# First expert gate/up, a row gather and a residual store reordered at the seam between the shared FFN and the expert steps

## The edit

Four edits. TensorE: `expert_gate_up(0)` runs ahead of `down(2)` and waits for five of the six hidden halves (`h_ready` 5) in place of six; the wait for the last `shared_added` goes to the two first `expert_down`. GpSimd: `gather_rows(3)` is issued before the wait for the base stores in place of inside the loop's second round. ScalarE: of the three base stores the first stays, the second goes behind `gate(0)`, and the last goes behind `read_xsT(1)`, ahead of `read_hT(0)`; `scale_rows(1)` no longer stands behind the stores. VectorE: `expert_hidden(0)` runs ahead of the last `add_shared`.

```diff
@@ gpsimd
             pool.wait_ge(token_ready, 1)
-            for i in range(3):
+            for i in range(4):
                 gather_rows(i)
             pool.wait_ge(base_stored, 16 * B)
             gather_base(0)
             for i in range(NSTEP + 1):
-                if 3 <= i + 2 < NSTEP:
+                if 4 <= i + 2 < NSTEP:
                     gather_rows(i + 2)
@@ tensor, expert_down
                 pe.wait_ge(ehT_out, i + 1)
-                if not first2:
+                if first2:
+                    pe.wait_ge(shared_added, R)
+                else:
                     pe.wait_ge(ys_ready, i - 1)
@@ tensor
             transpose_rows(0, 0)
+            pe.wait_ge(h_ready, 2 * R - 1)
+            expert_gate_up(0, 0, 0)
             down(R - 1, (R - 1) % 2, False)
-            pe.wait_ge(h_ready, 2 * R)
-            expert_gate_up(0, 0, 0)
-            pe.wait_ge(shared_added, R)
             transpose_rows(1, 1)
             transpose_hidden(0)
@@ scalar
             scale_rows(0, 0, 0)
             read_xsT(0)
-            for g in range(NE, B):
+            store_base(NE)
+            scale_rows(1, 1, 0)
+            act.wait_ge(h_ready, 2 * R)
+            gate(0)
+            for g in range(NE + 1, B - 1):
                 store_base(g)
-            act.wait_ge(h_ready, 2 * R)
-            scale_rows(1, 1, 0)
-            gate(0)
             read_xsT(1)
+            store_base(B - 1)
             read_hT(0)
@@ vector
             add_shared(R - 2, (R - 2) % 2)
-            add_shared(R - 1, (R - 1) % 2)
 ...
             expert_hidden(0)
+            add_shared(R - 1, (R - 1) % 2)
             two_steps(0, True)
```

## What the kernel has to compute

```python
x = x + xattn(layernorm(x), ctx, ctx, mask)          # 77 context rows per batch
h = layernorm(x)
logits = h @ w_router.T                              # 16 experts, top 1
mask = one_hot(top_1(logits)); scores = sigmoid(logits) * mask
gate, up = split(einsum(scores.T * h, gate_up_proj)) # F = 512
expert_out = einsum(up * silu(gate), down_proj)
shared = silu(h @ w_gate.T) * (h @ w_up.T) @ w_down.T
x = x + shared + expert_out.sum(experts)
```

## Baseline

| | |
|---|---|
| median of 3 executions | 390.08 us (389.37 to 391.12) |
| the profiled execution's own time | 387.37 us |
| its span, first to last instruction | 385.7 us |
| TensorE matmul busy | 349.3 us, 91% of the span |
| VectorE, ScalarE, GpSimd busy | 191.4, 172.8, 159.6 us |
| DMA moved | 58.04 MB |
| seam between leftover FFN and expert steps | about 240 to 266 us of the span |

### Its profile

How to read it: one execution, slowest core, us unless ns; L and a number is a source line. 1 busy time by engine, 2 the same in 40 slices (tenths; PEclk the granted TensorE clock), 3 DMA queues, 4 the chain that set the end, 5 groups by cost and what they waited for, 6 DMA issues and landing times.

```text
span 385.7 us, 9343 instructions
## 1 busy us (share of the span) xinstructions
PE 349.3 (91%) x3068; PEld 224.6 (58%) x3068; DVE 191.4 (50%) x567; ACT 172.8 (45%) x472; POOL 159.6 (41%) x271
## 2 busy tenths in 40 slices
PE   3858898999999999998999999979998999999990
PEld 2545666777777777776776888433444344444440
DVE  2589899967958849767742761211212121212110
ACT  2278969665574655656642302222333333323320
POOL 6266656423522623423221011353464646474531
PEclk9999999999999999999999999998999999999996
DMA  7510102020089200000014999385457888698600
GB/s 216 216 45 3 45 9 64 14 59 2 28 280 397 103 0 27 27 18 12 27 38 144 401 262 406 108 301 215 127 195 270 265 309 276 226 315 316 218 14 21
DMA packets 23614, 58.04 MB, mean 151 GB/s; under 512 B 7307, under 2 KB 14493, under 8 KB 20128
## 3 DMA queue, kind: packets, MB, share of 16 engines
q1 hardware_dynamic: 16992, 50.16, 37.0%
q0 software_dynamic: 2880, 6.31, 4.9%
q10 hardware_dynamic: 3712, 1.22, 1.4%
HBM read 149.94 MB, written 6.82 MB: 406 GB/s over the span
## 4 chain that ended last, share of the span: by engine, by line
PE 31%; issue 27%; POOL 16%; DVE 14%; ACT 5%; DMA 4%; POOLq 1%; DVEq 0%; ACTq 0%
PE ps L668 8%; POOL xs L521 5%; POOL attT L529 5%; PE ps L674 5%; PE ps L595 4%; PE ps L610 3%; DMA rows<-score 3%; POOL pool_carrier L510 3%; POOL out L536 3%; PE ps L649 2%; DVE arena L1154 2%; PE ps L620 2%; ACT arena L962 2%; DVE den L1163 2%; PE ps L635 2%
## 5 line engine op out<-in xcount | busy, mean ns | idle before, releaser
L468 POOL TENSOR_TENSOR arena<-arena,rden 128x308 f32<-128x308 f32 x64 | 44.7, 700 | 93.9 <-DVE rden L1167 93.2
L962 ACT ACTIVATE arena<-arena,negtop 128x77 f32<-128x77 f32 x256 | 70.6, 350 | 19.2 <-DVE negtop L1159 19.2
L1383 DVE TENSOR_TENSOR act_g<-act_g,ps 128x512 f32<-128x512 f32 x20 | 13.7, 687 | 88.1 <-PE ps L884 74.2
L510 POOL TENSOR_TENSOR pool_carrier<-neghalf 1x1 f32<-1x1 f32 x60 | 11.0, 183 | 76.7 <-DVE qT L1390 43.8
L620 PE MATMUL ps<-ident,arena 128*77 128x128 f32 x256 | 39.8, 280 | 2.7 <-ACT arena L970 2.7
L884 PE MATMUL ps<-own,qT 128*32 128x512 f32 x320 | 38.1, 618 | 4.3 <-DMA own<-w_experts 3.4
L668 PE MATMUL ps<-xn2T,w_gu 128*128 (+1 forms) x160 | 39.5, 390 | 0.6 <-ACT xn2T L975 0.6
L620 PEld LDWEIGHTS ps<-ident,arena 128*77 128x77 f32 x256 | 29.2, 147 | 11.1 <-issue 7.1
L668 PEld LDWEIGHTS ps<-xn2T,w_gu 128*128 128x128 f32 x160 | 28.8, 190 | 10.0 <-issue 5.9
L884 PE MATMUL ps<-arena,qT 128*32 128x512 f32 x288 | 32.8, 595 | 0.7 <-DMA arena<-w_experts 0.5
L1062 ACT ACTIVATE qT<-ps 128x256 f32<-128x256 f32 x20 | 7.7, 383 | 54.6 <-PE ps L868 54.6
(11 more groups left out here) (157 smaller groups left out, 572.4 us busy)
## 6 DMA issues: line engine op xcount, KB each, us to landing
own<-w_experts SPq DMA_DIRECT2D x44, 1024.0 KB
arena<-w_experts SPq DMA_DIRECT2D x40, 1024.0 KB
own<-w_experts SPq DMA_DIRECT2D x44, 512.0 KB
arena<-w_experts SPq DMA_DIRECT2D x40, 512.0 KB
arena<-x SPq DMA_DIRECT2D x8, 256.0 KB, 3.1
xn2T<-w_experts SPq DMA_DIRECT2D x2, 1024.0 KB, 6.2
x<-w_experts SPq DMA_DIRECT2D x4, 512.0 KB, 7.2
rows<-xn_now SPq DMA_DIRECT2D x7, 256.0 KB, 2.6
```

The costliest lines, as they stand in the source:

```text
L468: pool.tensor_tensor(prob[k][:, :, :], prob[k][:, :, :], rden[k][:, :].rearrange("p (h o) -> p h o", o=1).to_broadcast([P, HU, K]), ALU.mu ...
L962: ins = act.activation(prob[k][:, h, :], prob[k][:, h, :], ACT.Exp, bias=negtop[k][:, h:h + 1])
```

## A guess before measuring

TensorE was taken as the bound, losing time at the seam to waits, late weights and a slow clock. 4.79 us won less 1.0 lost gives 3.8; 390.08 - 3.8 = 386.3 us, range 384.6 to 389.8.

## On the chip

The kernel now needs 0.54% less time.

The changed kernel takes 387.27 us (median of 19), the kernel before 388.49 us (median of 19, lower than the 390.08 of the three shown). The ratio of the two is 0.9946, interval 0.9923 to 0.9968: about 2.1 us faster, where 3.8 were forecast; the two medians are 1.2 us apart. The page says span 384.7 us against 385.7. The ratios leave out executions more than 1.5% above the fastest of their kernel, which is why a ratio and two medians can differ by a few tenths of a per cent. The two traces also begin the seam at different times, 240.16 and 241.47 us, so I compare from the start of `transpose_rows(0)` on; TensorE's order first differs right behind it.

What follows compares the result with a forecast made beforehand.

Steps and rivals of the forecast that it cites:

- TensorE's new order: At the seam, `expert_gate_up(0)` starts at 241.08 us and `expert_gate_up(1)` at about 249.05 in place of 249.93: 0.88 us won.
- The weights of step 2: Asked for by SyncE at 245.19 us, there at 254.8, before `expert_gate_up(2)` is due at 255.35; the 2.42 us idle goes.
- The slack of 0.55 us: Ahead of `expert_gate_up(2)`: its weights were to be there 0.55 us before the product is due.
- The clock: At `expert_gate_up(2)` on TensorE: without the idle the clock stays at full, which wins 1.61 us.
- The full gain of 4.79 us: At the start of `expert_gate_up(3)`: 0.88 us at the first step, 2.30 of waiting, 1.61 of slow clock.
- What is late next: The last base store lands at 254.2 us, delaying GpSimd's queue behind it; loss of 1.0 us ahead of `transpose_hidden(3)`.
- The formula: Loss ahead of `transpose_hidden(3)`: store landing, base gather time and row gather time, less 260.6; 1.0 us forecast.
- base gather: `gather_base(0)` on GpSimd behind the last base store: taken as 2.9 us, in queues just emptied; measured median 4.2.
- three signs that it is wrong: At the seam: base store landing after 256, idle ahead of `transpose_hidden(2)`, or granted clock of 0.50 from 245 to 270.
- the gathers eat most of it: Rival, GpSimd's queue: both gathers long, loss 3 to 5 us, result 388.3 to 390.3 us; chance 0.12.
- The rival of the slow clock: At `expert_gate_up(2)`: timed runs lack the slow clock, so 1.61 us is no gain; 2.2 us won, 387.9; chance 0.08.
- The starved store: Rival: the last base store takes 9.5 us, lands at 258.4, and the kernel gets slower, 393.0 us; chance 0.08.

Runs made afterwards that it cites:

- the VectorE run: The changed kernel with `expert_hidden(2)` run ahead of `expert_rows(0)` on VectorE, once: ratio 0.9997 to the kernel before.
- The free store: The changed kernel with the last leftover product added into a spare buffer, so the last base store goes out ahead of step 2's weights: ratio 0.9874 to the kernel before.
- the weights held back: The changed kernel with SyncE asking for step 2's weights only when all base stores have landed: ratio 1.0116 to the kernel before.

## Afterwards

### Why the prediction was right, and where its size was off

- **TensorE's new order: right.** `expert_gate_up(0)` came 0.94 us after `transpose_rows(0)`, which is 241.10 on the old time line (predicted 241.08), product 1 at 249.18 (249.05), product 2 at 255.48 (255.35).
- **The weights of step 2: right, with less room.** No idle ahead of `expert_gate_up(2)` in the first trace. In the second and in the VectorE run it waited 0.31 and 0.39 us, 10.5 us after the request, where 9.6 were taken. The slack of 0.55 us was about nothing.
- **The clock: right for the first trace.** Its windows show 1.00 where before had 0.50:

```profile
260.00:261.00 1.00, 1.00 (x20) 0.60 (x16) 0.00 (x0) 0.00 (x0) 0.00 (x0) 1.00 1.04 410
```

- **The full gain of 4.79 us: right.** The free store gave 4.78 us at the last product (134.44 - 129.66) against the first trace of before, 5.9 against the second, and 0.9874 in the ratio.
- **What is late next: right for the path through GpSimd in the first trace, too small in size.** The formula, loss = store + base gather + row gather - 260.6, had 254.2, 2.9 and 4.5 in it, a loss of 1.0. From the request for weights, taken at 245.19, the store took 10.1 us, not 9.0, so 255.3. The base gather took 4.5, not 2.9. The row gather took 2.8, not 4.5. The formula gives 2.0 with these; 1.8 us were lost.
- **A second path was left out.** On VectorE `expert_hidden(2)` stands behind `expert_rows(0)`, and so behind the same base gather. The prediction named three signs that it is wrong: an idle ahead of `transpose_hidden(2)`, a base store landing after 256, and a granted clock of 0.50. The first stands in both traces of the changed kernel (0.38 and 2.74 us), the other two in the second. In the second trace the three terms are 256.5 (11.3 us after the request), 5.9 and 2.8, and the formula gives 4.6, which is just how far product 4 was behind that of the free store. That agreement is luck: `expert_hidden(3)` was done 0.2 us before `transpose_hidden(3)` was due, and the time had gone in 0.2 us of waiting for weights, 2.74 us ahead of `transpose_hidden(2)`, and a stretch at the slow clock. The run with only VectorE's order changed and the first trace with only GpSimd's changed show that with a base gather near 6 us either path by itself leaves product 4 late by 4.6 to 4.9 us.
- **The term that was mis-sized is the base gather.** I took 2.9 us because the queues would be empty by then. It took 4.3 to 6.0 us in all traces where it followed a late store. The queues were not empty: by the prediction's own steps product 1 ends at 249.05 + 3.64 = 252.69, so the weights of step 3 are asked for near 253.2, ahead of the gather at 254.9, and the prediction doesn't list them. SyncE's timeline and the DMA view of 257.3 to 261.9 us, while the gather was under way, have them:

```profile
254.57 2.28 SPq L341 DMA_DIRECT2D arena<-w_experts  x4
```
```profile
q1 hardware_dynamic: 231, 0.88, 58.3%
```

- In the kernel before and with the weights held back, the gather went out 0.4 and 0.2 us ahead of a request for weights, and took 2.9 and 2.8 us. No run moved the weights of step 3 alone, so this cause is read from the traces and not tested. The median 4.2 was the better guess. The store's landing was taken 1.1 us too early, the row gather 1.7 us too long.
- **The forecast and the rival "the gathers eat most of it" are both true, in different executions.** I gave the rival 0.12. Nine traces have TensorE's new order and a store among the weights. In three of them, of three different kernels, the weights of step 2 (10.5 to 10.8 us after the request), the store (11.3 to 11.5) and the base gather (5.8 to 6.0) were all late together, and those executions took 390.13 to 393.75 us; in the other six none was (the gather 4.3 to 4.8). The changed kernel kept 3.0 us of its gain at product 4 in one trace and 0.2 in the other, and the 2.1 us measured lie between. What makes an execution one of the three stays open.
- **The rival of the slow clock** was half right: the fall is in both traces of before, yet not in the run with TensorE's old order, after 2.15 us of idle.
- **The starved store** did not decide in the first trace: 6.1 us, not 9.5. In the second it took 7.3 us and landed at 256.5 on the old time line, past the 255.5 that this rival named as enough together with the slow clock, and the gain was gone there.
- **The time was met in part by luck.** 387.27 us is 1.0 above the forecast of 386.3, which was worked out from 390.08 for before. Against the 388.49 measured beside it the same 3.8 us would have given 384.7.

### What to carry to other kernels

When a load is asked for earlier, list what else will be in the queues then, and who waits for it. Here a 256 KB store that took 2 us took 6 because 2.1 MB of weights were asked for four microseconds before it, and halving it did not help; asked for one microsecond before it, they made it take 4. List also the load after that one: the gather behind the store met the weights of the next step. If a late transfer can't be made early, look on every engine for what stands behind it without needing it. Here mending VectorE's wait alone won nothing; mending GpSimd's alone won as much in the ratio as mending both, yet did not help in one of its two traces. And price an edit that ends in slack of half a microsecond by several traces: the same kernel, traced twice, lost 1.8 and 4.6 us at one place.

### What was not expected of the hardware

The granted clock fell to 0.50 after idles of 2.42, 2.49, 2.74, 3.06, 3.14, 3.32 and 7.03 us and stayed at full after one of 2.15 us. A store issued about 4 us after a request for weights on another queue landed 9.7 to 11.5 us after that request, with hardly a packet moved until the weights' packets were nearly all through: 5.7 us for 128 KB, 6.1 us for 256 KB. Issued 1.0 us after the request, 256 KB took 4.0 us.
